# First feed-forward phase: the order of a tile's DMA issues on SyncE, product transposes ahead of stores and residual load

### What is the reference?

```python
x = x + linear_attention(layernorm(x), ctx)
x = x + ffn0(layernorm(x))            # the block of the change
x = x + softmax_attention(layernorm(x), ctx)
x = x + ffn1(layernorm(x))

def act_quant(x):
    scale = 127.0 / clip(max(abs(x), -1, keepdims), 1e-5)
    return clip(round(x * scale), -128, 127) / scale
def bitlinear(x, w):
    return einsum('bsd,od->bso', act_quant(x), weight_quant(w))
def ffn0(x):                          # 512 -> 1664 -> 512
    gate = silu(bitlinear(x, w_gate))
    up = bitlinear(x, w_up)
    return bitlinear(gate * up, w_down)
```

### What was edited?

In the first feed-forward phase (`skew` false) the two transposes of hq of tile n are issued right behind the load of x. The store of y, the load of x_res and then the store of ynT follow them. The transpose of xq stays last. The order of the second feed-forward phase is as it was.

```diff
@@ crossbar_tile(n, k) of sync(sp) @@
             if not skew and n + 3 < NT:
                 load_x(n + 3)
-            if late:
-                sp.wait_ge(done["ynT"], n - 1)
-                sp.dma_start(d["xnT"][n - 2], ynT[:, :, :]).then_inc(storedT, 16)
+            if not skew and front:
+                turn_hq(n)
             row = n - 2 if skew else n - 1
             if 0 <= row < NT:
                 sp.wait_ge(done["y"], row + 1)
                 sp.dma_start(out_t[row], y[:, :]).then_inc(stored, 16)
             if n == 0 or row >= 0:
                 if row + 1 < NT:
                     sp.dma_start(x_res[:, :], x_t[max(row + 1, 0)]).then_inc(loaded["res"], 16)
+            if late:
+                sp.wait_ge(done["ynT"], n - 1)
+                sp.dma_start(d["xnT"][n - 2], ynT[:, :, :]).then_inc(storedT, 16)
             if skew and n == NT:
@@
             if skew and prep:
                 turn_x(n + 2)
-            if front and not (skew and n == NT - 1):
+            if skew and n < NT - 1:
                 turn_hq(n)
             if not skew and prep:
                 turn_x(n + 2)
```

### What did one profiled run look like?

One profiled execution on the slowest core, in us unless ns is written; L12 is line 12 of the kernel. 1 busy time (PEld: TensorE's weight loads), 2 busy tenths in 40 slices (PEclk: granted clock), 3 DMA queues, 4 the chain that ended last, 5 costly groups with the idle time before them and its releaser, 6 DMA issues.

```text
span 1734.3 us, 28222 instructions
## 1 busy us (share of the span) xinstructions
PE 1643.4 (95%) x9428; PEld 1322.7 (76%) x9428; DVE 1255.7 (72%) x2762; ACT 1031.4 (59%) x2063; POOL 822.8 (47%) x902
## 2 busy tenths in 40 slices
PE   7999999888877999999999999999999999889997
PEld 7999989644446898988888888888888898744343
DVE  4333566577766787797877878778788787769996
ACT  4654546266646565675665665656666566546764
POOL 1111111265566446365463554645646446337775
PEclk9999999899998999999999999999999999989999
DMA  8755565667653211214213124121133211245553
GB/s 294 277 232 199 221 271 230 236 167 205 162 141 140 86 62 54 92 50 146 74 49 97 49 76 145 50 86 60 49 98 122 86 61 48 96 145 123 123 126 94
DMA packets 168646, 222.05 MB, mean 128 GB/s; under 512 B 82896, under 2 KB 116688, under 8 KB 164176
## 3 DMA queue, kind: packets, MB, share of 16 engines
q1 hardware_dynamic: 168528, 220.58, 39.4%
HBM read 157.23 MB, written 44.96 MB: 117 GB/s over the span
## 4 chain that ended last, share of the span: by engine, by line
PE 53%; DVE 11%; POOL 5%; issue 4%; DMA 4%; SPq 2%; ACT 1%; DVEq 0%; POOLq 0%; ACTq 0%
PE c_A L65 17%; PE c_D L65 9%; PE c_C L65 5%; PE c_B L65 5%; PE c_B L1849 3%; PE c_C L1849 3%; POOL d_h L1299 2%; PE c_C L1840 2%; PE c_D L1840 2%; DMA b_hqT<-b_hq 2%; DVE d_up L1413 2%; PE b_ps L1025 2%; PE c_A L1840 2%; PE c_B L1840 1%; DVE d_gate L1409 1%
## 5 line engine op out<-in xcount | busy, mean ns | idle before, releaser
L2016 ACT ACTIVATE c_probs<-c_probs,c_n_bias,c_q_scale 128x384 f32<-128x384 f32 (+1 forms) x256 | 192.9, 756 | 172.8 <-DVE c_n_bias L2284 171.1
L2155 POOL TENSOR_TENSOR c_k_sse<-c_k_ss,c_consts 128x2 f32<-128x2 f32 x64 | 12.6, 197 | 436.0 <-DVE c_k_ss L2239 435.9
L2295 DVE TENSOR_SCALAR c_probs<-c_probs,c_p_inv 128x384 f32<-128x384 f32 (+1 forms) x256 | 104.6, 452 | 4.5
L65 PE MATMUL c_D<-c_wq_hi,c_xnT_hi 128*128 128x512 f32 x256 | 105.7, 413 | 0.0
L65 PE MATMUL c_D<-c_wq_hi,c_xnT_lo 128*128 128x512 f32 x256 | 100.4, 392 | 0.0
L65 PE MATMUL c_D<-c_wq_lo,c_xnT_hi 128*128 128x512 f32 x256 | 99.8, 390 | 0.0
L2235 DVE TENSOR_TENSOR c_oT_lo<-c_A,c_oT_hi 128x512 fp32r<-128x512 f32 x64 | 44.2, 691 | 73.0 <-ACT c_oT_hi L2030 72.9
L65 PE MATMUL c_A<-c_probsT_hi,c_v_hi 128*128 128x512 f32 x224 | 89.2, 398 | 0.2 <-DVE c_probsT_lo L2235 0.2
L65 PE MATMUL c_A<-c_probsT_hi,c_v_lo 128*128 128x512 f32 x224 | 88.6, 395 | 0.0
L65 PE MATMUL c_A<-c_probsT_lo,c_v_hi 128*128 128x512 f32 x224 | 88.5, 395 | 0.0
L2143 POOL TENSOR_TENSOR c_q_rows<-c_q_a,c_q_b 128x512 f32<-128x512 f32 x64 | 83.5, 1305 | 6.9 <-POOL c_q_b L2139 3.8
(11 more groups left out here) (304 smaller groups left out, 5761.3 us busy)
## 6 DMA issues: line engine op xcount, KB each, us to landing
a_ffn_raw<-in_ffn_w SPq DMA_DIRECT2D x8, 3072.0 KB, 17.2
a_ffn_raw<-in_ffn_w SPq DMA_DIRECT2D x8, 2496.0 KB, 10.3
c_raw_xn<-xnT SPq DMA_DIRECT2D x64, 256.0 KB, 3.3
c_raw_ctx<-in_ctxT SPq DMA_DIRECT2D x32, 512.0 KB, 4.8
c_x_res<-xw SPq DMA_DIRECT2D x32, 512.0 KB, 3.7
xw<-c_y SPq DMA_DIRECT2D x32, 512.0 KB, 3.2
ffn_ternary<-a_ffn_out SPq DMA_DIRECT2D x4, 1536.0 KB, 15.0
ffn_ternary<-a_ffn_out SPq DMA_DIRECT2D x4, 1248.0 KB, 8.5
```

What stands on the lines that cost most here:

```text
L65: mm = pe.matmul(out, a, b, start=(k == 0), stop=(k == n - 1))
L2016: ins = act.activation(probs[:, u, j, 0:kb * P], probs[:, u, j, 0:kb * P], ACT.Exp, bias=n_bias[:, u, j:j + 1], scale=q_scale[:, u // 2, h ...
L2295: ins = dve.tensor_scalar(row, row, p_inv[:, u, j:j + 1], None, ALU.mult)
```

### What were the times without the change?

| | before |
|---|---|
| median of 3 runs | 1733.09 us |
| profiled execution, its own time | 1736.09 us |
| span of the profile | 1734.3 us |
| PE busy | 1643.4 us (95%) |
| DVE busy | 1255.7 us (72%) |
| ACT busy | 1031.4 us (59%) |
| POOL busy | 822.8 us (47%) |
| PE, DVE busy in 352 to 422 us | 61.99 and 54.85 of 70.00 us |
| share of the DMA engines in 352 to 422 us | 0.70 |
| granted TensorE clock there | 0.98 |

### What did the forecast say?

The prediction took no engine as full, with the chain of waits running largely through the turned products. Of at most 14 us (11 us plus some 3 us) it counted half, 7 us, giving 1726 us, range 1717 to 1735 us.

### What happened to the run time?

The kernel needs nearly the same time, 0.3% less.

The changed kernel takes 1728.89 us (median of 20 runs, 1721.77 to 1733.23) against 1733.18 us before (median of 20 runs, 1727.68 to 1736.04). The ratio is 0.997 with a 95% interval of 0.9961 to 0.9979: about 4 to 5 us faster. The profiled execution of the changed kernel took 1727.74 us and has a span of 1726.0 us, 8.3 us under the profiled one of before. That pair of profiles shows more than the medians do, as the profiled execution of before lies 2.9 us over its median (1736.09 us) and that of after 1.2 us under its own. 1.6 us of the 8.3 us is there before the first transpose of hq is issued.

The account below looks back on a forecast made before the run.

Parts of the forecast that it names:

- The bound, turned products on the chain and no engine full: First feed-forward phase: no engine full, about 10.6 us a tile, the chain of waits largely through the turned products (hqT).
- Three issues in front of the transposes, 1.4 us a tile: SyncE in the first feed-forward phase: with three issues out from in front, hq transposes start about 1.4 us earlier.
- The long issues of the load for the residual may only pass to the transposes: SyncE's x_res load issues, 3.9% of 185 us on the chain: their length may only move to the hq transposes.
- Half of it lost to a second loop, the load of x, its moments, the rounding and transpose of the next x: Loop before the next load of x, at nearly the same pace: where it ends last, earlier transposes give nothing.
- The size, 7 us: First feed-forward phase: half of the at most 14 us that the three issues hold on the chain comes back.
- Handed on through the attention phase: Attention phase, full on TensorE: it starts the 7 us earlier.
- The way to the other side, y waiting for the later load of the residual: x_res load queues behind two transposes, y waits: 0.7 us a tile, 1744 us; slower by over 0.5% given 0.07.
- The other part of that rival: Same slower case, 1744 us in all: the later stores delay the transpose and load of x; no size of its own.

### Why was the prediction right, and by how much it was off?

The main cause of the 4.3 us gained is that SyncE used to issue three transfers in front of a tile's product transposes at the moment at which the products were ready. Per tile hq, the rounded products, waited 1.9 us for SyncE (30.3 us over 16 tiles); with the change it waits 0.25 us (4.0 us). TensorE's standing still for the turned products (hqT) fell from 23.9 to 2.4 us. The forecast was 1726 us with a range of 1717 to 1735 us, and the measured 1728.89 us lies inside. The main mechanism was right, the account of what the issues cost was too simple, and the gain was put too high.

**The bound, turned products on the chain and no engine full:** right. TensorE's busy time over 345 to 520 us, 175 us, only rose as the tiles closed up, from 148.0 to 151.2 us. The pace of a tile was read too fast: from the first transpose of the first tile to that of the sixteenth it is 165.0 us in 15 steps, 11.0 us a tile and not 10.6 us. With the change it is 10.5 us.

**Three issues in front of the transposes, 1.4 us a tile:** the size was near (1.6 us on average; the wait before the change was 1.3 us in seven of 16 tiles and up to 4.1 us), but the account was too simple. The issues don't cost their own durations. With the store of y and the load for the residual left in front and only the store of ynT moved behind, the kernel took 1728.74 us. With the store of ynT left in front and the other two moved behind, it took 1726.3 us. Either half brings all of it. In one tile of the kernel before, SyncE waited for the copy of ynT until 408.13 us. That was 0.2 us before the first half of the products was ready, and behind it stood the store of y, ready since 407.20 us, and the load for the residual. The order of the waits made them late, and then they ran in front. In nine of the 14 tiles with such a store the copy of ynT was 0.2 us ahead of the products, and in five 0.3 to 1.6 us behind them. This is the copy of ynT in the timeline before:

```profile
407.56 0.57 ACT L1201 COPY b_ynT<-b_ps 128x512 f32<-128x512 f32 x1
```

The Trainium skill, "DMA: Bandwidth & Descriptors", section "Anatomy of one DMA — SWDGE (gpsimd) path", says that a semaphore wait of a DMA happens on the issuing sequencer before the dispatch, as the DMA engines themselves don't wait on semaphores. By that rule everything later in the same engine's program stands behind one such wait; the trace agrees, with two transfers that could have gone out from 407.20 us on issued at 408.54 and 409.02 us, right behind the store of ynT at 408.15 us.

**The long issues of the load for the residual may only pass to the transposes:** they passed to others. Before, two of these issues took 2.11 and 2.25 us; after, none took over 0.58 us, but two of the store of ynT took 1.78 and 1.89 us and one of the transpose of xq 1.76 us. The longest of the first transposes of hq fell from 2.52 to 1.35 us.

**Half of it lost to a second loop, the load of x, its moments, the rounding and transpose of the next x:** the mechanism was right. With a second buffer for x, so that the load is no part of that loop, the same change of order brings 9.2 us (1730.09 to 1720.85) instead of 4.3 us. The buffer alone brings 3.7 us (1733.75 to 1730.09), with an interval of 0.9971 to 0.9996. Two loops of nearly one pace hide each other: each repair alone brings less than in company.

**The size, 7 us:** this is the term that was mis-sized. The medians give 4.3 us, the ratio 5.2 us. The pair of profiles has the phase 6.7 us shorter, but it is one execution of each kernel. The forecast took the issues' share of the chain, 14 us, as the most to be had and halved it by judgement. What was taken away was larger, 26.3 us in sum by which the transposes of hq follow their products more closely, and what reached the end was smaller, a fifth of it or less (5.2 of 26.3 us). The two errors point opposite ways, so that the total came out near by luck in part. Much of the rest turned up as TensorE waiting for xqT, the turned input of the gate and up products, 14.3 us where it was 0.7 us.

**Handed on through the attention phase:** right; its first and last residual adds are 8.4 and 8.2 us earlier in the profiles, one amount.

**The way to the other side, y waiting for the later load of the residual:** it hardly happened. Over 345 to 520 us VectorE waited for x_res, that load, this much:

```profile
DVE b_y L1472 <- DMA b_x_res<-xw: 0.6, 3, 0.3
```

The down projection takes 2.97 us behind the landing of the turned products, and the load lands in that time. The other part of that rival, later stores that delay the transpose of xq, is a likelier cost: with only y's store and the residual's load moved, TensorE waited 5.9 us for xqT and not 14.3 us, and the kernel took 1726.3 us. This is not shown. The intervals, 0.9942 to 0.9967 and 0.9961 to 0.9979, overlap, so that a difference between the two orders isn't settled.

### What carries over to other kernels?

An engine that issues DMAs works through its waits in order, so look at when each issue could have gone out, not at how long issues take: a transfer that is ready early is free in front of a long wait and expensive behind it. List for a tile when each transfer's data is ready, and try the issues in that order, with the one that the slowest loop needs first where two are ready together. Where two loops have nearly the same pace, expect a fraction of the removed wait from either alone, and try both repairs together before either is judged: here they brought 4.3 and 3.7 us alone and 12.9 us together. Before two profiles' chains of waits are compared, look where each chain begins: here that of after held nothing from before 508.81 us.

### What did the runs show of the hardware?

TensorE's clock was part of the difference between the two profiles. In the kernel before, a down projection of 13 matmuls took 2.97 us in most tiles and 4.65 us behind a stop of 3.42 us for hqT. This is the timeline of TensorE in two tiles before:

```profile
424.32 2.97 PE L1025 MATMUL b_ps<-b_w_down,b_hqT 128*128 128x512 bf16 x13
...
436.96 4.65 PE L1025 MATMUL b_ps<-b_w_down,b_hqT 128*128 128x512 bf16 x13 [3.42 <-DMA b_hqT<-b_hq]
```

The granted clock over 422 to 470 us was 0.96 before and 1.00 after (1.00 is the upper level, 2.4 GHz). These are the stretch of 422 to 470 us before and those of 345 to 422, 422 to 470 and 470 to 520 us after, with the busy times of TensorE, its weight loads, VectorE, ScalarE and GpSimd, the granted clock, the DMA share and GB/s:

```profile
422.00:470.00 48.00, 40.36 (x210) 20.53 (x209) 35.76 (x79) 30.45 (x36) 27.29 (x47) 0.96 0.75 192
...
345.00:422.00 77.00, 67.89 (x358) 35.20 (x356) 61.01 (x141) 50.40 (x60) 47.35 (x69) 0.98 0.70 175
422.00:470.00 48.00, 42.20 (x228) 22.18 (x227) 37.85 (x90) 33.37 (x40) 27.89 (x43) 1.00 0.76 202
470.00:520.00 50.00, 41.12 (x227) 25.69 (x226) 31.04 (x62) 24.57 (x32) 34.79 (x45) 0.97 0.55 143
```

The stop is gone after the change and with it 1.7 us of slow matmuls in that tile. This is one execution of each kernel, and how often it happens is not known. Further on in the phase, stops of 0.65 to 2.68 us before the down projection were followed by ones of 2.97 us, but the phase's first down projection took 4.65 us in both kernels, behind stops of 2.20 and 2.16 us. Behind the ten loads of constants that SyncE issues in one row (472 to 476 us before, 466 to 470 us after) a slow down projection stays in both kernels: 4.98 us behind a stop of 5.47 us for hqT before, and 4.47 us behind a stop of 4.26 us for the products h after.
